# DLRM interaction kernel: embedding columns turned in runs of four per batch row, squares summed along rows of sixteen instead of added

## The diff under test

Four things change together.

- A unit of turned columns is stored as [batch row b][column g] instead of [g][b]: each transpose writes its 128 values 16 bytes apart. `xh`, `xl` and `xs` keep their sizes and are now flat, so their copies and DMAs move the same runs as before. `project` reads and writes them in that order; for the sixth unit (2 columns) its two matmuls write pairs.
- A `sq` buffer holds two quads, [batch row][16 values]; `square` writes quad by quad, 4 values in a run, runs 64 bytes apart. There is no `acc`.
- DVE sums each pair of quads along the rows of sixteen into one column of `z_part` (four sums of 128x2048 to 128x128 a side), then `z_part` into `z` (128x512 to 128x128). They stand where the adds of the odd quads stood; the adds are gone.
- The rings `xh` and `xl` have three slots instead of four, which gives the room in SBUF.

The diff, without the declarations of the tensors and with the flat slices of `restack`, `high_half` and `low_half` left out:

```diff
-XR = 4
+XR = 3
+SUMS = QUADS // 2
+SUM_E = E // SUMS
...
-        xh = sb("xh", [KT, XR, G, TB], F32R)
+        xh = sb("xh", [KT, XR, TB * G], F32R)
...
+        sq = [sb(f"sq{k}", [P, TB, SUM_E], F32) for k in range(SQ)]
+        z_part = sb("z_part", [P, TB, SUMS], F32)
-        turned = [pb(f"turned{k}", [P, G, TB], F32) for k in range(2)]
+        turned = [pb(f"turned{k}", [P, TB * G], F32) for k in range(2)]
-        at_sums = lambda s, h: s * (SIDES * (QUADS - 1)) + h * (QUADS - 1)
+        at_sums = lambda s, h: s * (SIDES * SUMS) + h * SUMS
...
+                    rows = turned[u % 2][0:KT, 0:SIZE[u] * TB].rearrange("p (b g) -> p b g", g=SIZE[u])
                     for g in range(SIZE[u]):
                         e0 = G * u + g
-                        mm = pe.transpose(turned[u % 2][0:KT, g, :], x[...][...], ident[:, :])
+                        mm = pe.transpose(rows[:, :, g], x[...][...], ident[:, :])
...
-                    cols = SIZE[u] * TB
+                    size = SIZE[u]
+                    bank = delta[quad % 2][:, (n % 2) * 2 * NB:(n % 2 + 1) * 2 * NB].rearrange("p (b g) -> p b g", g=G)
                     for m, j in enumerate(js):
-                        c = (n % 2) * 2 * NB + m * cols
-                        mm = pe.matmul(delta[quad % 2][:, c:c + cols], ws[:, :],
-                                       xs[i % XS][:, j, 0:SIZE[u], :].rearrange("p g b -> p (g b)"), start=True, stop=True)
+                        mm = pe.matmul(bank[:, :, m * size:(m + 1) * size], ws[:, :],
+                                       xs[i % XS][:, j, 0:size * TB].rearrange("p (b g) -> p b g", g=size), start=True, stop=True)
...
                 def square(s, h, quad):
                     act.wait_ge(projected, at_quads(s, h) + quad + 1)
-                    if quad == 0:
-                        to = acc[h]
-                    else:
-                        wait(act, summed, at_sums(s, h) + quad - 1 - (SQ - 1))
-                        to = sq[(h * (QUADS - 1) + quad - 1) % SQ]
-                    act.activation(to[:, :], delta[quad % 2][:, :], ACT.Square).then_inc(squared, 1)
+                    part = quad // 2
+                    if quad % 2 == 0:
+                        wait(act, summed, at_sums(s, h) + part - (SQ - 1))
+                    first = (quad % 2) * (SUM_E // 2)
+                    act.activation(sq[part % SQ][:, :, first:first + SUM_E // 2].rearrange("p b (k g) -> p k b g", g=G),
+                                   delta[quad % 2][:, :].rearrange("p (k b g) -> p k b g", b=TB, g=G), ACT.Square).then_inc(squared, 1)
...
-                def add(s, h, quad, p):
-                    ...
-                    dve.tensor_tensor(acc[h][:, :], acc[h][:, :], sq[...][:, :], ALU.add).then_inc(summed, 1)
-                    if quad == QUADS - 1:
-                        dve.wait_ge(summed, at_sums(s, h) + quad)
-                        dve.tensor_reduce(z[p][:, h * TB:(h + 1) * TB], acc[h][:, :].rearrange("p (e b) -> p b e", b=TB), AX.X, ALU.add)
+                def add(s, h, part, p):
+                    dve.wait_ge(squared, at_quads(s, h) + 2 * part + 2)
+                    if part == 0:
+                        wait(dve, z_ready, s * SIDES + h)
+                    dve.tensor_reduce(z_part[:, :, part], sq[part % SQ][:, :, :], AX.X, ALU.add).then_inc(summed, 1)
+                    if part == SUMS - 1:
+                        dve.wait_ge(summed, at_sums(s, h) + SUMS)
+                        dve.tensor_reduce(z[p][:, h * TB:(h + 1) * TB], z_part[:, :, :], AX.X, ALU.add).then_inc(z_ready, 1)
...
-                            todo += [(QUAD_AT[h][q] + ADD_LAG, "add", (h, q)) for q in range(QUADS)]
+                            todo += [(QUAD_AT[h][2 * m + 1] + ADD_LAG, "add", (h, m)) for m in range(SUMS)]
```

More of the change, by code:

```diff
@@ L163, in build @@
         row_no = {ch: sb(f"row_no{ch}", [KP, ch], F32) for ch in sorted(set(PAIR_CH))}
-        xh = sb("xh", [KT, XR, G, TB], F32R)
-        xl = sb("xl", [KT, XR, G, TB], F32R)
-        xs = [sb(f"xs{k}", [3 * F, J, G, TB], F32R) for k in range(XS)]
+        xh = sb("xh", [KT, XR, TB * G], F32R)
+        xl = sb("xl", [KT, XR, TB * G], F32R)
+        xs = [sb(f"xs{k}", [3 * F, J, TB * G], F32R) for k in range(XS)]
         ws = sb("ws", [3 * F, U], F32R)
         ident = sb("ident", [P, P], F32)
[L170 to L175, removed]
+        sq = [sb(f"sq{k}", [P, TB, SUM_E], F32) for k in range(SQ)]
+        ids_all = sq[0][0:PAIRS * STEPS, 0:2 * NB // SUM_E, :].rearrange("p b e -> p (b e)").bitcast(I32)
+        ids_low = sq[1][0:PAIRS * STEPS, 0:DUP * NB // SUM_E, :].rearrange("p b e -> p (b e)").bitcast(F16).rearrange("p (d c) -> p d c", d=DUP)
+        z_part = sb("z_part", [P, TB, SUMS], F32)
         z = [sb(f"z{k}", [P, NB], F32) for k in range(2)]
@@ L337, in restack @@
                         for c in copies:
-                            sp.dma_start(to[c:3 * F:3, :, 0:size, :].rearrange("p j g b -> p j (g b)").bitcast(F32),
-                                         half[:, i % XR, 0:size, :].rearrange("p g b -> p (g b)").bitcast(F32)).then_inc(stacked[i % XS], 16)
+                            sp.dma_start(to[c:3 * F:3, :, 0:size * TB].bitcast(F32), half[:, i % XR, 0:size * TB].bitcast(F32)).then_inc(stacked[i % XS], 16)
                 def load_dense(s):
@@ L472, in transpose @@
                     wait(pe, xl_ready, at_units(s, h) + u - 1)
+                    rows = turned[u % 2][0:KT, 0:SIZE[u] * TB].rearrange("p (b g) -> p b g", g=SIZE[u])
                     for g in range(SIZE[u]):
                         e0 = G * u + g
-                        mm = pe.transpose(turned[u % 2][0:KT, g, :], x[2 * p + h][:, e0:e0 + EG * (KT - 1) + 1:EG], ident[:, :])
+                        mm = pe.transpose(rows[:, :, g], x[2 * p + h][:, e0:e0 + EG * (KT - 1) + 1:EG], ident[:, :])
                     mm.then_inc(turned_up, 1)
@@ L540, in high_half @@
                         act.wait_ge(stacked[last % XS], at_stack(then, last))
-                    act.activation(xh[:, i % XR, 0:SIZE[u], :], turned[u % 2][0:KT, 0:SIZE[u], :], ACT.Copy).then_inc(xh_ready, 1)
+                    act.activation(xh[:, i % XR, 0:SIZE[u] * TB], turned[u % 2][0:KT, 0:SIZE[u] * TB], ACT.Copy).then_inc(xh_ready, 1)
                 def dense_half(s):
@@ L643, in low_half @@
                     i = h * UNITS + u
-                    dve.tensor_tensor(xl[:, i % XR, 0:SIZE[u], :], turned[u % 2][0:KT, 0:SIZE[u], :],
-                                      xh[:, i % XR, 0:SIZE[u], :].bitcast(F32), ALU.subtract).then_inc(xl_ready, 1)
+                    dve.tensor_tensor(xl[:, i % XR, 0:SIZE[u] * TB], turned[u % 2][0:KT, 0:SIZE[u] * TB],
+                                      xh[:, i % XR, 0:SIZE[u] * TB].bitcast(F32), ALU.subtract).then_inc(xl_ready, 1)
                 def dense_rest(s):
@@ L656, in fill @@
                     dve.tensor_reduce(x_slots[2 * p + h][:, 2 * k:2 * k + 2, 0:E], parts, AX.X, ALU.add).then_inc(filled, 1)
-                def add(s, h, quad, p):
[L659 to L664, removed]
-                    if quad == QUADS - 1:
-                        dve.wait_ge(summed, at_sums(s, h) + quad)
-                        dve.tensor_reduce(z[p][:, h * TB:(h + 1) * TB], acc[h][:, :].rearrange("p (e b) -> p b e", b=TB), AX.X,
-                                          ALU.add).then_inc(z_ready, 1)
+                def add(s, h, part, p):
[6 more added lines that the diff above has]
+                        dve.tensor_reduce(z[p][:, h * TB:(h + 1) * TB], z_part[:, :, :], AX.X, ALU.add).then_inc(z_ready, 1)
                 def rows(s):
```

## The program it belongs to

```python
# ids (2048, 39), 39 tables (rows x 64, fp32), inner_w (128, 39)
e = stack([tbl_f[ids[:, f]] for f in range(39)], axis=1)     # (2048, 39, 64)
delta = einsum('uf,bfe->bue', inner_w, e)
z = sum(delta * delta, axis=-1)                              # (2048, 128)
h = concatenate([z, dense_ctx], axis=1)                      # dense_ctx (2048, 16)
h = maximum(h @ W_top1 + b_top1, 0)                          # 512
h = maximum(h @ W_top2 + b_top2, 0)                          # 256
y = h @ W_top3                                               # (2048, 1)
```

## Baseline

| | us |
|---|---|
| median of 3 runs | 570.52 |
| lowest, highest | 567.47, 572.12 |
| the profiled execution, its own time | 569.8 |
| its span in the trace | 568.1 |
| mean granted TensorE clock, share of 2.4 GHz | 0.916 |

### Its profile

How to read it: one execution, slowest core, us unless ns; L and a number is a source line. 1 busy time by engine, 2 the same in 40 slices (tenths; PEclk the granted TensorE clock), 3 DMA queues, 4 the chain that set the end, 5 groups by cost and what they waited for, 6 DMA issues and landing times.

```text
span 568.1 us, 10177 instructions
## 1 busy us (share of the span) xinstructions
PE 445.9 (78%) x3376; PEld 388.9 (68%) x3376; DVE 440.6 (78%) x716; ACT 224.3 (39%) x312; POOL 412.0 (73%) x343
## 2 busy tenths in 40 slices
PE   0556869887799769968999879967998799865566
PEld 0556858786688659857878668856987698744334
DVE  2899759898689967868988967868989998854631
ACT  2543124243244433423533433443544444443432
POOL 6888778778777778778887878778887887872000
PEclk9997999899899888988999889988999999966677
DMA  6773477667776666748776666747766886474510
GB/s 174 211 198 88 116 213 228 201 176 191 187 210 191 192 165 172 212 111 222 207 197 188 192 177 177 211 123 223 213 203 171 227 218 187 129 214 123 183 50 1
DMA packets 67594, 100.43 MB, mean 177 GB/s; under 512 B 15750, under 2 KB 22554, under 8 KB 67548
## 3 DMA queue, kind: packets, MB, share of 16 engines
q1 hardware_dynamic: 56696, 88.61, 52.1%
q0 software_dynamic: 10752, 11.03, 10.3%
q10 hardware_dynamic: 100, 0.16, 0.1%
HBM read 36.31 MB, written 0.16 MB: 64 GB/s over the span
## 4 chain that ended last, share of the span: by engine, by line
POOL 72%; issue 19%; PE 4%; DMA 2%; SPq 1%; ACT 1%; DVE 1%; POOLq 0%; ACTq 0%
POOL x_all L389 72%; PE side L456 2%; PE side L448 1%; SPq L338 1%; PE delta L489 1%; DMA xs<-xl 1%; ACT sq_all L557 1%; DMA x_all<-tbl,idx 0%; DMA dense_f<-dense_t 0%; PE side L461 0%; PE turned L475 0%; DVE z L668 0%; DMA idx<-ids 0%; SPq L347 0%; ACT h L566 0%
## 5 line engine op out<-in xcount | busy, mean ns | idle before, releaser
L389 POOL DMA_INDIRECT x_all<-tbl,idx x336 | 411.3, 1224 | 103.6 <-issue 101.8
L431 PE MATMUL side<-table,onehot 125*128 125x192 bf16 x2496 | 245.2, 259 | 43.8 <-DVE table L718 19.1
L431 PEld LDWEIGHTS side<-table,onehot 125*128 125x128 bf16 x2496 | 218.1, 104 | 68.7 <-issue 48.8
L489 PE MATMUL delta<-xs,ws 117*128 117x512 f32 (+1 forms) x272 | 121.8, 488 | 63.2 <-DMA xs<-xl 48.5
L664 DVE TENSOR_TENSOR acc_all<-acc_all,sq_all 128x1024 f32<-128x1024 f32 x112 | 136.5, 1219 | 18.3 <-ACT sq_all L557 17.3
L541 ACT ACTIVATE xh<-turned 117x512 fp32r<-117x512 f32 x96 | 54.0, 562 | 208.4 <-PE turned L475 201.2
L637 DVE TENSOR_SCALAR onehot<-idh,row_no 125x1024 bf16<-125x1024 f16 x312 | 130.1, 481 | 6.9 <-DMA idh<-ids 6.9
L656 DVE TENSOR_REDUCE x_all<-side 128x128 f32<-128x384 f32 x144 | 77.0, 551 | 64.2 <-PE side L431 63.2
L557 ACT ACTIVATE sq_all<-delta 128x1024 f32<-128x1024 f32 x112 | 112.4, 1022 | 28.9 <-PE delta L489 27.9
L489 PEld LDWEIGHTS delta<-xs,ws 117*128 117x128 f32 x272 | 52.4, 211 | 82.6 <-DMA xs<-xl 41.5
L475 PEld LDWEIGHTS turned<-ident,x_all 128*117 128x117 f32 x352 | 86.3, 310 | 9.3 <-DMA x_all<-tbl,idx 6.1
(11 more groups left out here) (30 smaller groups left out, 80.5 us busy)
## 6 DMA issues: line engine op xcount, KB each, us to landing
xs<-xh SPq DMA_DIRECT2D x160, 234.0 KB
xs<-xl SPq DMA_DIRECT2D x80, 234.0 KB
idh<-ids SPq DMA_DIRECT2D x72, 224.0 KB
x_all<-tbl,idx POOLq DMA_INDIRECT x336
xs<-xh SPq DMA_DIRECT2D x32, 117.0 KB
x_all<-tbl SPq DMA_DIRECT2D x12, 224.0 KB
idh<-ids SPq DMA_DIRECT2D x72, 26.0 KB
xs<-xl SPq DMA_DIRECT2D x16, 117.0 KB
```

The lines of the kernel that those rows point to most:

```text
L389: pool.indirect_dma_start(x_slots[k][:, f, 0:E], None, tables[f], bass.IndirectOffsetOnAxis(idx[k][:, f:f + 1], 0),).then_inc(gathered[k], 16)
L431: mm = pe.matmul(side[n % 2][:, q * PARTS * E:(q + 1) * PARTS * E], onehot[k % OHR][:, c, q, h * TB:(h + 1) * TB], table[k][:, q, c, :, :] ...
L489: mm = pe.matmul(delta[quad % 2][:, c:c + cols], ws[:, :], xs[i % XS][:, j, 0:SIZE[u], :].rearrange("p g b -> p (g b)"), start=True, stop= ...
```

## On the chip

Faster: a run takes 3.9% less time than it did.

The changed kernel took 546.8 us (median of 4 runs, 545.34 to 548.83), the one before 569.0 us in 4 runs of its own: ratio 0.961, 95% interval 0.954 to 0.968. That is 22 us less, where 17 were forecast. The profiled execution was one of 547.94 us, with a span of 546.1.

A forecast was written before the change was run, and what follows sets the result against it. GpSimd's gathers, held up by VectorE's adds and felt by PE through SP's index loads, were taken as the bound. Terms: -13.0 - 3 - 4.7 - 0.1 + 1 + 3 = -16.8 us, forecast 553.5 us, range 543 to 570.

The forecast's parts named there:

- Adds hold gathers up, sums don't: GpSimd's gathers: an add in progress delays them, a tensor_reduce doesn't; removing all 112 adds takes away some 51 us of waiting.
- VectorE -10 us: Summing the squares on VectorE: four long sums and a short one cost 0.65 us less a side, 10 us in all.
- The path through SP's queue: SP's index loads wait for late gathers, delaying restacks and PE; four PE gaps go, 13.0 us, plus 3 for the clock.
- The last block: PE's 5.66 us wait for gathered rows at the last block goes, about 1 us comes back: -4.7 us.
- Lumpier VectorE: Long sums in VectorE's queue make fills and low halves up to 1 us later: +3 us (0 to 8).
- Turns: PE's transposes writing 4 bytes in every 16 of PSUM, mostly hidden under weight loads: +1 us, bounds 0 and 24.
- Squares and rings 0: ScalarE's squares written in 16-byte runs, and xh and xl rings of three slots: each put at no cost.
- The very end: Final add and strided sum (1.22 + 1.87 us) become a long and a short sum (2.28 + 0.68): -0.1 us.
- rival 4: More gained: less VectorE work, unhindered GpSimd, clock holds, small restack and fill waits go, a further 8 us: 545; chance 0.11.
- Rival 1: PE's gaps only move, to waits for VectorE's long sums and late restacks: -6 us, 564.5; chance 0.19.
- Rival 2: Strided PSUM writes of the transposes slow PE at line 475: 24 us against a gain of 18, 576; chance 0.09.
- Rival 3: VectorE's sums run at the strided pace, +5.4 us a side, +86 us: 570 to 600; chance 0.06, shared with slow squares.

## Afterwards

### Why the prediction was right, step by step

- *Adds hold gathers up, sums don't.* Shown from both sides: sums in place of adds in the old kernel give 547.3 us, two-input instructions of the adds' length in the new one 569.0. The size was right too: 51 us of waiting were to go, 53.8 went (71.9 - 18.1), 48.0 of it from gathers begun under adds.
- *VectorE -10 us.* Right for sums and adds: 146.0 + 11.0 against the 167.3 of before. It brought nothing by itself that can be told, as costed: the old kernel with sums in place of adds has VectorE's load of before and the new kernel's time.
- *The path through SP's queue.* The path is real and the gaps went, but their standing was wrong. I counted 13.0 us for the gaps, 3 for the clock and 4.7 for the last block as three gains. The later index load shows that they are one, the lateness of GpSimd's chain. The sum came out near because GpSimd left the path: 14.7 us went in the four steps, where I had 13 + 3. What the clock alone gave there was not measured; it rose from 0.94 to 0.96 in that window.
- *The last block* was mis-sized: -4.7 forecast, 7.7 us went. Besides the wait of 5.66 us, one of the restacks in the same stretch came sooner (PE waited 2.22 us for it, 4.42 before); what moved it was not tested.
- *Lumpier VectorE*, +3: not settled. The old kernel with short sums in place and the changed kernel with long ones take 547.3 and 547.0 us, which speaks for nothing; half as long sums gave 543.6 us, which speaks for 3, with overlapping intervals.
- *Turns*, +1: nothing to be seen, four loads take 0.97 to 0.98 us in both kernels. No row shows the upper bound of 1.73 to 1.9 ns a value for a strided PSUM write; the look-ups showed 0.81. Squares and rings 0: right. *The very end*, -0.1: the tail was 0.8 us shorter.
- By the windows the sum reads -14.7 + 0.5 - 7.7 + 0.7 - 0.8 = -22.0 instead of -16.8. The likeliest case named 547 to 560; the result, 546.8, lies a hair under it and nearer to the 545 of rival 4 than to the 553.5 of the forecast. The mechanism was right, the size 5 us short: mainly the last block (3.0 us) and a charge for lumpiness that the windows do not show as a loss.
- *Rival 1* (the gaps only move) describes what happens when the gaps alone are removed, not when the gathers are made shorter. *Rival 2*'s mechanism exists and is large where nothing covers it (+127 us on the look-ups), at about the half pace that the prediction estimated, and its cover was read rightly. *Rival 3* fell with 2281 ns. *Rival 4* has the nearest time, but not for its reason: PE's waits for restacks fell from 48.5 to 36.7 us, which is no more than the four gaps (13.0 us), and its waits for fills only from 18.3 to 15.2.

### What to carry to other kernels

When GpSimd's instruction stream is on the critical path, look at what VectorE runs while it works. The cost of a VectorE instruction that holds a gather up is about its share of the time multiplied by half its length, for each gather (51 us counted and 48.0 measured for the adds; 93 and 96.1 for those twice as long), so long ones cost most. The number of SBUF tensors alone doesn't tell which ones hold: adds with two SBUF inputs did, a tensor_reduce of one SBUF input did not, and the one-hot comparison (tensor_scalar, bf16 out) did, 16.9 of the 18.1 us that are left. Look in the trace at how long the gathers are that begin under each. A gap that one queue shows may be the bottleneck's lateness felt early; moving the wait tells, since a symptom comes back elsewhere and the end stays. In a fixed order, look at the last round by itself: what stands behind a read-out there has nothing left to hide under.

### What was not expected of the hardware

- Doubling the length of VectorE's two-input instruction at the same total time cost 40 us (609.6 against 569.0). Two of 1.22 us back to back let a waiting gather in between in 33 of 55 cases and held it through both in 20.
- A one-hot comparison of 0.48 us holds a gather up as well, 1203 ns on average against 944, while a sum of 2.28 us does not (946).
- A matmul that writes one fp32 in every 8 bytes of PSUM takes 0.81 ns a column against 0.42 at the full clock, 1.9 times as long, while a group of turns, writing 4 bytes in 16, took the same 0.97 to 0.98 us as before.
- Taking one idle stretch of 4.85 us from in front of the last MLP also brought it to a granted clock of 0.99 instead of 0.78 (its first pair took 0.70 against 1.22 us), 2.3 us on top of the 4.9, so an edit worth 4 to 5 us by the timeline gave 7 to 9.
